# Two stacked depthwise convolutions on one core: rows to the halo without a scratch, Y's eviction amid its statistics, and SP's order around X's rows

## Chip, cores and metric

One NeuronCore of a Trainium2 chip. The metric is the device time of one execution in microseconds, lower is better.

## What is computed

The input x is (4, 96, 128, 128) in float32. Two stages follow each other, each adding to x a convolution of its group-normalized self; a group is 3 of the 96 channels of one image:

```python
def _gn(v, G=32, eps=1e-05):
    B_, C_, H_, W_ = v.shape
    g = v.reshape(B_, G, C_ // G, H_, W_)
    m = jnp.mean(g, axis=(2, 3, 4), keepdims=True)
    s = jnp.var(g, axis=(2, 3, 4), keepdims=True)
    return ((g - m) / jnp.sqrt(s + eps)).reshape(v.shape)

# stage 1: one 5x5 stencil per channel in effect (1x1, 3x3 and 5x5 depthwise, and the input, summed)
out = alpha[0] * x + alpha[1] * dw(x, w1, 0) + alpha[2] * dw(x, w3, 1) + alpha[3] * dw(x, w5, 2)
x = x + out(_gn(x))
# stage 2: one 3x3 stencil and a bias for all channels
x = x + (conv3x3(_gn(x), w) + b)
```

## The kernel before

**Units.** The 32 groups are worked on in 16 units of two groups; the stages are called X (5x5) and Y (3x3). Image rows lie on partitions: one group's image is cut into an upper and a lower half of 64 rows each, so that group 0 has partitions 0 to 63 and group 1 partitions 64 to 127, and the halves lie behind each other in a partition. A unit holds 4 images (batches), 3 channels and 2 halves of 128 columns per partition. `xt` keeps the float32 data of four pairs of units.

**Stages of a unit.** DVE takes statistics of the loaded data (`x_stats`, L727, and `y_stats`, L743, two `bn_stats` per batch). TensorE sums them over partitions (`mean_product`, L434, `var_product`, L444), DVE and ACT make scale and offset (`deviations` L645, `root` L529, `affine` L661). ACT writes the normalized unit twice, in float32 and as the fp16 high part `gn` (`normalize`, L533); POOL subtracts to get the fp16 low part (`low_part`, L861). TensorE convolves along the rows with banded 64x64 weights (`conv`, L383; a step is one tap with one weight part, four matmuls, one for each half and group; 15 steps per channel for X, 9 for Y). What crosses the border between the two halves of an image, two rows for X and one for Y, comes from a small product with `halo` as moving operand (`edge`, L423), the last of a channel (chunk). DVE evicts PSUM into `xt` (`evacuate`, L685); for Y's second half ACT copies the sums across partitions (`cross_over`, L556) and POOL adds them (`cross_add`, L873).

**The halo before.** `halo` holds, per group, 60 partitions for X (3 parts x 4 border rows x 5 taps) and 18 for Y (3 x 2 x 3): each border row shifted by each tap. `edges_out` (L203) writes the border rows of `gn` to a scratch in DRAM, eight transfers for X and four for Y; `edges_in` (L227) waits until they have landed and reads them into the halo with overlapping windows, two transfers. SP issues these, but for Y's last unit, where ACT does (L608).

**Order.** Nothing is scheduled at run time: each engine has its list and semaphores. In period j TensorE does X's unit j and then Y's unit j - 2 (L479 to L517); ACT and POOL normalize X's unit j + 1 and Y's j - 1; DVE evicts Y's j - 3 (rest), takes the statistics of X's j + 2, evicts X's j and takes Y's statistics of j (L815 to L836). SP's list (L347 to L363) is, in period j: Y's rows out (unit j - 2), three bands of weights (`load_band`), every second period two runs of weights (`save_pair`), Y's rows in, then the four batches of a bulk transfer (`in_and_out`, L332; two transfers per batch): loads of a pair of units in odd periods, stores in even ones. X's rows (unit j + 1) go out behind the second batch and in behind the third:

```python
in_and_out(j, (0, 1))
if j + 1 < NU:
    edges_out(sp, X, j + 1)
in_and_out(j, (2,))
if j + 1 < NU:
    edges_in(sp, X, j + 1)
in_and_out(j, (3,))
```

In the trace all of TensorE's tile products stand at L378, all evictions at L698, DVE's statistics at L642, SP's bulk loads and stores at L251 and L264, the bands at L304, the runs at L285, X's rows out at L216 and L217, Y's at L221 and L224, and rows in at L238.

Of the kernel before, what the change touches and what calls it, by code (L numbers as in the profile page):

```python
# [5 lines left out]
def preact_conv_stack(nc: bass.Bass, x: bass.AP, w1: bass.AP, w3: bass.AP, w5: bass.AP, alpha: bass.AP,  # L6
# [47 lines left out]
    with ctx:  # L54
# [7 lines left out]
        edge_dram = [nc.dram_tensor(f"edge_scratch{s}", [2, 2, 3, 2, FAR[s], ROW], fp16, kind="Internal").ap() for s in (X, Y)]  # L62
# [74 lines left out]
        edges_landed = [sem(f"edges_landed{s}") for s in "XY"]  # L137
# [57 lines left out]
        def halo_landed(n):  # L195

            return 32 * (n // 2 + 1)
# [5 lines left out]
        def edges_out(eng, s, i):  # L203

            p = i % 2
            pitch = gn[s][0:1, 0, 0, 0, 0, 0, :].ap[0][0]
            eng.wait_ge(lo_done[s], NB * (i + 1))
            if split(s, i):
                eng.wait_ge(lo_split_done[s], 2)
            eng.wait_ge(hi_done[s], NB * (i + 1))  # L210
            for side in range(2):
                if s == X:
                    for g in range(2):
                        row = R * g + (0, R - 2)[side]
                        src = gn[s][row:row + 2, p, :, 1 - side, :, :, :].rearrange("r h b c w -> r h (b c w)")
                        eng.dma_start(edge_dram[s][p, g, 0:2, side, :, :].rearrange("h r e -> r h e"), src).then_inc(edges_landed[s], 16)  # L216
                        eng.dma_start(edge_dram[s][p, g, 2, side, :, :], src[:, 0, :]).then_inc(edges_landed[s], 16)  # L217
                else:
                    row = (0, R - 1)[side]
                    src = gn[s][row:row + 1, p, :, 1 - side, :, :, :]  # L220
                    eng.dma_start(edge_dram[s][p, :, 0:2, side, 0, :],  # L221
                                  bass.AP(src.tensor, src.offset, [[R * pitch, 2], [2 * ROW, 2], [1, ROW]]))\
                       .then_inc(edges_landed[s], 16)
                    eng.dma_start(edge_dram[s][p, :, 2, side, 0, :],  # L224
                                  bass.AP(src.tensor, src.offset, [[R * pitch, 2], [1, ROW]])).then_inc(edges_landed[s], 16)

        def edges_in(eng, s, i):  # L227

            p = i % 2
            taps = TAPS[s]  # L230
            rows = 2 * FAR[s]
            n = 3 * rows * len(taps)
            eng.wait_ge(edges_landed[s], (128, 64)[s] * (i + 1))
            if i >= 2:
                eng.wait_ge(conv_done[s], 4 * CG * (i - 1))
            for g in range(2):
                src = edge_dram[s][p, g, 0, 0, 0:1, :]
                eng.dma_start(halo[s][R * g:R * g + n, p, :, :, :].rearrange("r b c w -> r (b c w)")[:, 0:EDGE],  # L238
                              bass.AP(src.tensor, src.offset + taps[0], [[ROW, 3 * rows], [1, len(taps)], [1, EDGE]]))\
                   .then_inc(halo_in[s][p], 16)  # L240
# [28 lines left out]
        def _(sp):  # L269
# [44 lines left out]
            edges_out(sp, X, 0)  # L314
# [6 lines left out]
            edges_in(sp, X, 0)  # L321
            save_pair(1, k_out)
            sp.wait_ge(halo_ones, 1)
# [23 lines left out]
            for j in range(PERIODS):  # L347
                y = j - LAG
                if 0 <= y < LAST:
                    edges_out(sp, Y, y)  # L350
                if 1 <= j < LAST:
                    load_band(j + 1)
                if j % 2 == 0 and 2 <= j < NU - 2:
                    save_pair(j // 2 + 1, k_out)
                if 0 <= y < LAST:
                    edges_in(sp, Y, y)
                in_and_out(j, (0, 1))
                if j + 1 < NU:
                    edges_out(sp, X, j + 1)
                in_and_out(j, (2,))  # L360
                if j + 1 < NU:
                    edges_in(sp, X, j + 1)
                in_and_out(j, (3,))  # L363
# [7 lines left out]
        def _(pe):  # L371
# [51 lines left out]
            def edge(s, i, c):  # L423

                if c == 0:
                    pe.wait_ge(halo_in[s][i % 2], halo_landed(i))
# [52 lines left out]
            for i in range(PERIODS):  # L479
# [21 lines left out]
                elif i < NU:  # L501
                    conv(X, i, 0, None, i + 2 if i > 2 else None)
                    conv(X, i, 1)
# [16 lines left out]
        def _(act):  # L520
# [70 lines left out]
            for j in range(2, NU + 1):  # L591
# [4 lines left out]
                if j + 1 < NU:  # L596
                    normalize(X, j + 1)
                    normalize(Y, j - 1, (0, 1, 2))
                    cross_over(y, 0)
                    normalize(Y, j - 1, (3,))  # L600
                    cross_over(y, 1)
                else:
# [5 lines left out]
            edges_out(act, Y, LAST)  # L608
            edges_in(act, Y, LAST)
# [8 lines left out]
        def _(dve):  # L618
# [124 lines left out]
            def y_stats(i):  # L743
                dve.wait_ge(evac_done[X], CG * (i + 1))
                for b in range(NB):
                    st = stats_of(Y, i, b)
                st.then_inc(stats_done, 1)
# [67 lines left out]
            for i in range(3, PERIODS):  # L815
                y = i - LAG
                evacuate(Y, y - 1, 1)
# [12 lines left out]
                if i < NU:  # L830
# [4 lines left out]
                    y_stats(i)  # L835
                evacuate(Y, y, 0)  # L836
            evacuate(Y, LAST, 1)
# [3 lines left out]
        def _(pool):  # L841
# [40 lines left out]
            pick_rows = pick_x[:, :, 0:HX].rearrange("k q (u s j t) -> k q u s j t", u=3, s=2, t=K5)  # L882
# [7 lines left out]
            for q, side, row in ((0, 1, 1), (1, 0, 3)):  # L890
                for u in range(3):
                    m = K5 if u == 2 else 0
                    at = 6 * u + 3 * side
                    pk = nc.gpsimd.tensor_copy(pick_y[:, q, at:at + 3], mid[:, row, m + 1:m + 4])
# [60 lines left out]
```

## Time and profile before

| | us |
|---|---|
| median of 2 runs | 422.85 (421.44 and 424.26) |
| profiled execution, its own time | 421.58 |
| its span in the profile | 419.8 |
| mean granted clock of TensorE | 0.917 |

Busy shares of the span are 76% for TensorE, 76% for DVE, 72% for ACT, 62% for POOL. A row of an engine's timeline gives start, duration, engine, line, operation, tiles and the number of instructions merged; an idle time just before stands at its end in brackets with what ended it. SPq and ACTq are the queues of SP and ACT that issue transfers; the duration of an issue is that of the issuing instruction, not that of the transfer.

### The profile page before, as it was taken

The page shows a single profiled execution, that of the slowest core. Times are in us where ns is not written, and L with a number is a line of the kernel's source. Part 1 is how long each engine was busy: PE and PEld are TensorE (multiplying, and loading weights), DVE is VectorE, ACT ScalarE, POOL GpSimd, SP SyncE. Part 2 cuts the span into 40 slices and gives each one's busy share as a digit, 9 for nine tenths or more (in the row PEclk, how much of TensorE's full clock was granted, in tenths as well). Part 3 has the DMA queues.
Part 4 walks back from the last instruction along what each step waited for, and adds up shares of the span by engine and source line. Part 5 has one row for each costly group of instructions (what it writes and reads, how often), then busy time and mean ns, then how long its engine had stood idle before and what let it go on. Part 6 is the DMA issues. An engine that isn't in the chain of part 4 may idle for free.

```text
span 419.8 us, 12579 instructions
## 1 busy us (share of the span) xinstructions
PE 318.3 (76%) x5206; PEld 272.2 (65%) x5206; DVE 318.6 (76%) x688; ACT 304.1 (72%) x372; POOL 262.2 (62%) x206
## 2 busy tenths in 40 slices
PE   2493859646979798879787789788897979897540
PEld 2372547536979677668676578676786769896320
DVE  7874989864898888778979687959688867699520
ACT  1317635099999998969997968979697969957220
POOL 6415325078778786858776857858586858756511
PEclk9997698886999999989999899989899989999685
DMA  7579494201886669676966788676876526602955
GB/s 154 159 201 245 128 225 116 72 5 45 203 206 167 184 192 217 174 196 187 225 181 170 208 207 218 189 196 173 207 190 190 144 91 167 193 18 52 277 149 150
DMA packets 113213, 70.01 MB, mean 167 GB/s; under 512 B 4732, under 2 KB 110084, under 8 KB 113156
## 3 DMA queue, kind: packets, MB, share of 16 engines
q1 hardware_dynamic: 106464, 65.90, 60.4%
q10 hardware_dynamic: 6692, 3.30, 3.1%
q8 instruction: 41, 0.67, 0.7%
q14 instruction: 16, 0.13, 0.1%
HBM read 41.10 MB, written 28.09 MB: 165 GB/s over the span
## 4 chain that ended last, share of the span: by engine, by line
SPq 42%; DVE 21%; DMA 13%; ACT 6%; issue 6%; PE 6%; ACTq 2%; POOL 1%; POOLq 0%; DVEq 0%
DVE xt L698 10%; SPq L238 8%; SPq L264 8%; DVE stats L642 7%; SPq L216 5%; PE ps L378 5%; DMA edge_scratch<-gnX 5%; SPq L251 5%; SPq L304 4%; SPq L221 3%; DMA xt<-in_x_dram 3%; SPq L217 3%; SPq L224 3%; ACT gn_f L552 3%; DMA edge_scratch<-gnY 2%
## 5 line engine op out<-in xcount | busy, mean ns | idle before, releaser
L378 PE MATMUL ps<-gnX,band 64*64 64x512 f16 x2880 | 187.3, 408 | 41.7 <-DVE xt L698 30.3
L378 PEld LDWEIGHTS ps<-gnX,band 64*64 64x64 f16 x2880 | 162.4, 189 | 61.7 <-issue 53.6
L698 DVE SCALAR_TENSOR_TENSOR xt<-ps,unscale,xt 128x512 f32<-128x512 f32 (+1 forms) x194 | 143.7, 748 | 46.3 <-PE ps L378 43.9
L868 POOL TENSOR_TENSOR gnX<-gn_f,gnX 128x768 f16<-128x768 f32 x60 | 92.7, 1545 | 55.4 <-ACT gnX L553 55.4
L642 DVE BATCH_NORM_STATS2 stats<-xt 128x6 f32<-128x384 f32 x256 | 121.2, 546 | 7.9 <-DMA xt<-in_x_dram 7.3
L552 ACT ACTIVATE gn_f<-xt,g_add,g_mul 128x768 f32<-128x768 f32 x120 | 122.1, 1017 | 5.0 <-DVE g_add L682 4.3
L378 PE MATMUL ps<-gnY,band 64*64 64x512 f16 x1728 | 107.7, 392 | 5.9 <-DVE xt L698 5.9
L868 POOL TENSOR_TENSOR gnY<-gn_f,gnY 128x768 f16<-128x768 f32 x60 | 92.7, 1545 | 31.1 <-ACT gnY L553 31.1
L378 PEld LDWEIGHTS ps<-gnY,band 64*64 64x64 f16 x1728 | 92.0, 187 | 16.8 <-issue 8.7
L877 POOL TENSOR_TENSOR xt<-xt,cross 128x512 f32<-128x512 f32 x47 | 61.6, 1312 | 51.8 <-ACT cross L562 51.6
L562 ACT ACTIVATE cross<-ps,unscale 64x512 f32<-64x512 f32 x94 | 64.2, 683 | 26.4 <-PE ps L378 24.8
L553 ACT ACTIVATE gnX<-xt,g_add,g_mul 128x768 f16<-128x768 f32 x64 | 64.6, 1014 | 1.1 <-DVE g_add L682 1.1
L553 ACT ACTIVATE gnY<-xt,g_add,g_mul 128x768 f16<-128x768 f32 x64 | 64.7, 1015 | 0.0
L531 ACT ACTIVATE std<-var,eps_t 128x8 f32<-128x8 f32 x19 | 5.7, 301 | 68.2 <-DVE var L665 68.2
L378 PE MATMUL ps<-haloX,halo_wX 60*64 60x512 f16 x192 | 19.1, 396 | 11.7 <-DMA haloX<-edge_scratch 11.7
L378 PE MATMUL ps<-haloY,halo_wY 35*64 35x512 f16 x192 | 19.2, 393 | 4.9 <-DMA haloY<-edge_scratch 4.8
L440 PE MATMUL ps_s<-stats,ones_mean 64*64 64x32 f32 x76 | 6.0, 228 | 19.7 <-DVE stats L642 17.8
L440 PEld LDWEIGHTS ps_s<-stats,ones_mean 64*64 64x64 f32 x76 | 6.2, 146 | 21.9 <-issue 12.8
L378 PEld LDWEIGHTS ps<-haloX,halo_wX 60*64 60x64 f16 x192 | 6.6, 108 | 15.8 <-DMA haloX<-edge_scratch 15.3
L649 DVE TENSOR_REDUCE ps_s<-ps_s 128x8 f32<-128x32 f32 x19 | 3.8, 198 | 15.7 <-PE ps_s L440 15.7
L378 PEld LDWEIGHTS ps<-haloY,halo_wY 35*64 35x64 f16 x192 | 7.4, 108 | 9.2 <-DMA haloY<-edge_scratch 7.0
L447 PEld LDWEIGHTS ps_s<-stats,ones_var 64*64 64x64 f32 x76 | 6.8, 166 | 6.0 <-DVE stats L658 4.2
(78 smaller groups left out, 97.3 us busy)
## 6 DMA issues: line engine op xcount, KB each, us to landing
out_dram<-xt SPq DMA_DIRECT2D x56, 384.0 KB, 4.8
xt<-in_x_dram SPq DMA_DIRECT2D x48, 384.0 KB, 5.8
band<-diag_scratch SPq DMA_DIRECT2D x48, 160.0 KB, 2.8
haloX<-edge_scratch SPq DMA_DIRECT2D x32, 185.2 KB
xt<-in_x_dram SPq DMA_DIRECT2D x20, 192.0 KB, 4.1
xt<-in_x_dram ACTq DMA_DIRECT2D x12, 192.0 KB, 4.0
out_dram<-xt SPq DMA_DIRECT2D x12, 192.0 KB, 3.7
haloY<-edge_scratch SPq DMA_DIRECT2D x30, 55.5 KB
```

The source lines that it names most:

```text
L216: eng.dma_start(edge_dram[s][p, g, 0:2, side, :, :].rearrange("h r e -> r h e"), src).then_inc(edges_landed[s], 16)
L238: eng.dma_start(halo[s][R * g:R * g + n, p, :, :, :].rearrange("r b c w -> r (b c w)")[:, 0:EDGE], bass.AP(src.tensor, src.offset + taps[0 ...
L251: eng.dma_start(xt[HALVES[g], m % NX, b, :, :, :, :].rearrange("p u c e w -> p (u c e) w"), x[b, c:c + 2 * CG, :, :].rearrange("c (e p) w ...
L264: eng.dma_start(out[b, c:c + 2 * CG, :, :].rearrange("c (e p) w -> p (c e) w", e=2), xt[HALVES[g], m % NX, b, :, :, :, :].rearrange("p u c ...
L378: mm = nc.tensor.matmul(ps[to, c, half, :], weights(rows, half), moving(rows, half), start=first, stop=last)
L552: nc.scalar.activation(gn_f[:, f_slot(s, i, b), :, :, :], src, ACT.Identity, **by)
L553: nc.scalar.activation(gn_hi[s][:, i % 2, :, b, :, PAD:PAD + W].rearrange("p e c w -> p c e w"), src, ACT.Identity, **by).then_inc(hi_done ...
L562: cr = nc.scalar.activation(cross[to, c, :, :].rearrange("p b w -> p (b w)"), ps[frm, c, 1, :], ACT.Identity, scale=unscale[frm, NU * CG:N ...
L642: st = nc.vector.bn_stats(stats[:, q_of(at, i) % 2, at, b, e, :], flat[:, SUB * e:SUB * (e + 1)])
L698: ev = nc.vector.scalar_tensor_tensor(out=here, in0=ps[frm, c, half, :].rearrange("h (b w) -> h b w", b=NB), scalar=unscale[rows, at:at + ...
L868: nc.gpsimd.tensor_tensor(gn_lo[s][:, i % 2, :, b, :, PAD:PAD + W].rearrange("p e c w -> p c e w"), gn_f[:, f_slot(s, i, b), :, :, :], gn_ ...
L877: nc.gpsimd.tensor_tensor(here, here, cross[:, c, :, :], ALU.add).then_inc(cross_added, 1)
```

## The change

`edge_scratch` and its semaphores go. `edges` takes the place of `edges_out` and `edges_in`: for each group, side, border row and part it issues one transfer from one partition of `gn` to the 5 (X) or 3 (Y) partitions of `halo` that hold this row's taps, which now lie 12 (X) or 6 (Y) partitions apart; 24 transfers for a unit of X and 12 for one of Y. The weights of the halo (`pick_x`, `pick_y`) are laid out to match. On SP, Y's rows are issued at one place, at the period's start, and X's behind three batches of the bulk transfer with one batch behind them. On DVE, Y's chunk 0 is evicted ahead of Y's statistics, chunk 1 between their second and third batch. On TensorE the mean and variance products of the statistics move later. On ACT two batches of Y's normalization move behind the cross copies of chunks 0 and 1.

```diff
-        def halo_landed(n):
-            return 32 * (n // 2 + 1)
+        def halo_landed(s, n):
+            return 192 * FAR[s] * (n // 2 + 1)
...
-        def edges_out(eng, s, i):
+        def edges(eng, s, i):
             p = i % 2
+            taps = TAPS[s]
+            near = 2 * FAR[s]
             eng.wait_ge(lo_done[s], NB * (i + 1))
             if split(s, i):
                 eng.wait_ge(lo_split_done[s], 2)
             eng.wait_ge(hi_done[s], NB * (i + 1))
...
             if i >= 2:
                 eng.wait_ge(conv_done[s], 4 * CG * (i - 1))
             for g in range(2):
...
+                for side in range(2):
+                    for j in range(FAR[s]):
+                        q = FAR[s] * side + j
+                        row = R * g + (R - FAR[s]) * side + j
+                        for u in range(3):
+                            at = R * g + near * u + q
+                            src = gn[s][row:row + 1, p, u % 2, 1 - side, :, :, :]
+                            to = halo[s][at:at + 1, p, :, :, :]
+                            eng.dma_start(bass.AP(to.tensor, to.offset, [[3 * near * to.ap[0][0], len(taps)], [1, EDGE]]),
+                                          bass.AP(src.tensor, src.offset + taps[0],
+                                                  [[src.ap[0][0], 1], [1, len(taps)], [1, EDGE]]))\
+                               .then_inc(halo_in[s][p], 16)
...
-            edges_out(sp, X, 0)
+            sp.wait_ge(halo_ones, 1)
+            edges(sp, X, 0)
             sp.wait_ge(k_last_out, 16)
...
             load_band(1)
-            edges_in(sp, X, 0)
             save_pair(1, k_out)
-            sp.wait_ge(halo_ones, 1)
...
                 if 0 <= y < LAST:
-                    edges_out(sp, Y, y)
+                    edges(sp, Y, y)
...
-                if 0 <= y < LAST:
-                    edges_in(sp, Y, y)
-                in_and_out(j, (0, 1))
+                in_and_out(j, (0, 1, 2))
                 if j + 1 < NU:
-                    edges_out(sp, X, j + 1)
-                in_and_out(j, (2,))
-                if j + 1 < NU:
-                    edges_in(sp, X, j + 1)
+                    edges(sp, X, j + 1)
                 in_and_out(j, (3,))
...
-                    conv(X, i, 0, None, i + 2 if i > 2 else None)
-                    conv(X, i, 1)
+                    conv(X, i, 0, None, i + 2 if i > 2 else None, 12, None)
+                    conv(X, i, 1, None, i + 2 if i > 2 else None, None, 7)
...
-                    normalize(Y, j - 1, (0, 1, 2))
+                    normalize(Y, j - 1, (0,))
                     cross_over(y, 0)
-                    normalize(Y, j - 1, (3,))
+                    normalize(Y, j - 1, (1,))
                     cross_over(y, 1)
+                    normalize(Y, j - 1, (2, 3))
...
-            edges_out(act, Y, LAST)
-            edges_in(act, Y, LAST)
+            edges(act, Y, LAST)
...
-            def y_stats(i):
+            def y_stats(i, batches=range(NB)):
                 dve.wait_ge(evac_done[X], CG * (i + 1))
-                for b in range(NB):
+                for b in batches:
                     st = stats_of(Y, i, b)
-                st.then_inc(stats_done, 1)
+                if b == NB - 1:
+                    st.then_inc(stats_done, 1)
...
-                evacuate(Y, y - 1, 1)
+                if i == LAG + 1 or i > NU:
+                    evacuate(Y, y - 1, 1)
...
-                    y_stats(i)
                 evacuate(Y, y, 0)
+                if i < NU:
+                    y_stats(i, (0, 1))
+                    evacuate(Y, y, 1)
+                    y_stats(i, (2, 3))
```

## Rows read from the trace of the kernel before

**Rows 1.** The page, chain that ended last, by engine: share of the span.

```profile
SPq 42%; DVE 21%; DMA 13%; ACT 6%; issue 6%; PE 6%; ACTq 2%; POOL 1%; POOLq 0%; DVEq 0%
```

**Rows 2.** Chain of waits from 110 to 326 us, by line: share of it.

```profile
by line: SPq L238 15.8%; SPq L264 15.6%; SPq L216 10.4%; DMA edge_scratch<-gnX 9.8%; SPq L251 9.4%; SPq L304 7.1%; issue 6.3%; SPq L221 5.8%; SPq L217 5.6%; SPq L224 5.5%; SPq L285 2.8%; DMA edge_scratch<-gnY 2.3%; DMA haloX<-edge_scratch 2
```

**Rows 3.** Timeline of SP over two periods: start us, duration us, queue, line, transfer.

```profile
146.10 1.07 SPq L221 DMA_DIRECT2D edge_scratch<-gnY  x1
...
149.14 0.49 SPq L224 DMA_DIRECT2D edge_scratch<-gnY  x1
...
151.71 1.61 SPq L238 DMA_DIRECT2D haloY<-edge_scratch  x2
...
156.92 0.70 SPq L216 DMA_DIRECT2D edge_scratch<-gnX  x1
...
159.54 0.25 SPq L217 DMA_DIRECT2D edge_scratch<-gnX  x1
159.83 1.30 SPq L251 DMA_DIRECT2D xt<-in_x_dram  x2
163.81 1.67 SPq L238 DMA_DIRECT2D haloX<-edge_scratch  x2
...
167.05 0.58 SPq L221 DMA_DIRECT2D edge_scratch<-gnY  x1
...
168.83 0.49 SPq L224 DMA_DIRECT2D edge_scratch<-gnY  x1
...
171.33 1.58 SPq L285 DMA_DIRECT2D diag_scratch<-diag  x2
173.83 1.52 SPq L238 DMA_DIRECT2D haloY<-edge_scratch  x2
...
179.82 1.48 SPq L216 DMA_DIRECT2D edge_scratch<-gnX  x1
...
184.12 0.26 SPq L217 DMA_DIRECT2D edge_scratch<-gnX  x1
...
185.87 2.75 SPq L238 DMA_DIRECT2D haloX<-edge_scratch  x2
...
190.17 1.31 SPq L221 DMA_DIRECT2D edge_scratch<-gnY  x1
```

**Rows 4.** Issues of a line: count, duration in ns min/median/max, first and last start.

```profile
L217 SPq DMA_DIRECT2D edge_scratch<-gnX x64: 239/258/1181, 24.4 to 356.0; - x64
L224 SPq DMA_DIRECT2D edge_scratch<-gnY x30: 494/518/1683, 71.1 to 375.3; - x30
L238 SPq DMA_DIRECT2D haloX<-edge_scratch x32: 772/820/1433, 30.4 to 359.1; - x32
```

**Rows 5.** Windows: length; PE, PEld, DVE, ACT, POOL busy us; clock, DMA share, GB/s.

```profile
92.40:95.70 3.30, 0.00 (x0) 0.00 (x0) 0.00 (x0) 3.30 (x5) 2.76 (x2) 0.50 0.09 23
102.40:104.40 2.00, 2.00 (x43) 2.00 (x40) 1.90 (x7) 1.96 (x3) 0.88 (x2) 1.00 0.05 19
205.50:227.40 21.90, 18.21 (x326) 15.60 (x324) 18.20 (x39) 20.27 (x25) 17.12 (x12) 1.00 0.78 202
```

**Rows 6.** Timelines of DVE and TensorE (PE) within one period.

```profile
211.73 1.02 DVE L642 BATCH_NORM_STATS2 stats<-xt 128x6 f32<-128x384 f32 x2 [1.18 <-DMA xt<-in_x_dram]
214.22 6.90 DVE L698 SCALAR_TENSOR_TENSOR xt<-ps,unscale,xt 128x512 f32<-128x512 f32 x9 [1.47 <-PE ps L378]
...
204.90 0.49 PE L378 MATMUL ps<-gnX,band 64*64 64x512 f16 x4 [2.31 <-DVE xt L698]
...
214.14 3.46 PE L378 MATMUL ps<-gnX,band 64*64 64x512 f16 x60
```

**Rows 7.** Timelines of ACT's queue and TensorE at the tail.

```profile
391.84 1.19 ACTq L221 DMA_DIRECT2D edge_scratch<-gnY  x1
...
395.36 1.71 ACTq L224 DMA_DIRECT2D edge_scratch<-gnY  x1
...
405.52 1.50 PE L378 MATMUL ps<-haloY,halo_wY 35*64 35x512 f16 x12 [3.95 <-DMA haloY<-edge_scratch]
```

More of the change, by code:

```diff
@@ L61, in preact_conv_stack @@
         diag_dram = nc.dram_tensor("diag_scratch", [NK, WIN, RUN], fp16, kind="Internal").ap()
-        edge_dram = [nc.dram_tensor(f"edge_scratch{s}", [2, 2, 3, 2, FAR[s], ROW], fp16, kind="Internal").ap() for s in (X, Y)]
         k_w1 = sb("k_w1", [NK, 1])
@@ L136, in preact_conv_stack @@
         stored = [sem(f"stored{r}") for r in range(NX)]
-        edges_landed = [sem(f"edges_landed{s}") for s in "XY"]
         halo_in = [[sem(f"halo_in{s}{p}") for p in range(2)] for s in "XY"]
@@ L193, in crossed_to @@
             return sum(crossed(n, c) for n in range(i + 1) for c in range(CG))
-        def halo_landed(n):
-            return 32 * (n // 2 + 1)
+        def halo_landed(s, n):
+            return 192 * FAR[s] * (n // 2 + 1)
         def split(s, i):
             return (s, i) in ((X, 0), (Y, LAST))
-        def edges_out(eng, s, i):
+        def edges(eng, s, i):
             p = i % 2
-            pitch = gn[s][0:1, 0, 0, 0, 0, 0, :].ap[0][0]
+            taps = TAPS[s]
+            near = 2 * FAR[s]
             eng.wait_ge(lo_done[s], NB * (i + 1))
@@ L210, in edges_out @@
             eng.wait_ge(hi_done[s], NB * (i + 1))
[L211 to L233, printed above, removed]
             if i >= 2:
@@ L236, in edges_in @@
             for g in range(2):
[L237 to L240, printed above, removed]
+                for side in range(2):
[10 more added lines that the diff above has]
+                               .then_inc(halo_in[s][p], 16)
         def load_unit(eng, n, b, done):
@@ L425, in edge @@
                 if c == 0:
-                    pe.wait_ge(halo_in[s][i % 2], halo_landed(i))
+                    pe.wait_ge(halo_in[s][i % 2], halo_landed(s, i))
                 def used(rows):
@@ L881, in _ @@
             pool.wait_ge(k_step, 14)
-            pick_rows = pick_x[:, :, 0:HX].rearrange("k q (u s j t) -> k q u s j t", u=3, s=2, t=K5)
+            pick_rows = pick_x[:, :, 0:HX].rearrange("k q (t u s j) -> k q u s j t", u=3, s=2, t=K5)
             for q, side, js, rows in ((0, 1, 2, 0), (1, 1, 1, 0), (2, 0, 1, 4), (3, 0, 2, 3)):
@@ L892, in _ @@
                     m = K5 if u == 2 else 0
-                    at = 6 * u + 3 * side
-                    pk = nc.gpsimd.tensor_copy(pick_y[:, q, at:at + 3], mid[:, row, m + 1:m + 4])
+                    at = 2 * u + side
+                    pk = nc.gpsimd.tensor_copy(pick_y[:, q, at:HY:6], mid[:, row, m + 1:m + 4])
                 pk.then_inc(picks_ready, 1)
```

## Prediction

> **What bounds the kernel now.** I read the page's chain first: 42% of the span lies on SP's queue, twice DVE's share [rows 1]. SP computes nothing; it issues transfers, so its order and the time that one issue takes are the question. The chain of waits cut to 110:326 shows which lines: SP's row lines (L216, L217, L221, L224, L238) hold 43% of these 216 us, the flights of the rows to the scratch another 12%, the bulk lines L264 and L251 25%, the bands 7% [rows 2]. From about 111 us, where the paired loads set in, to 326, where the stores thin out, SP runs almost without a pause, and TensorE, DVE and ACT follow it.
>
> Two periods of SP show its budget, from Y's rows at 146.10 to those at 190.17, 44.1 us [rows 3]. The stretches that belong to the rows, first start to last end: Y out 3.53, Y in 1.61, X out 2.87, X in 1.67, Y out 2.27, Y in 1.52, X out 4.56, X in 2.75; together 20.8 us for 32 issues. Twice SP also waits until rows have reached the scratch, 161.13 to 163.81 and 172.91 to 173.83, 3.6 us. Everything else (16 bulk issues, six bands, one pair of runs, gaps) is 44.1 - 20.8 - 3.6 = 19.7 us.
>
> The compute engines have room. In the window 205.50:227.40 (21.9 us) TensorE is busy 18.21, DVE 18.20, ACT 20.27 by durations that overlap each other, at the full clock of 1.00; the DMA share is 0.78 [rows 5]. In that same period TensorE waits 2.31 us for DVE's eviction of Y's first chunk at its start, DVE 1.18 for loaded data and 1.47 for TensorE's products [rows 6].
>
> **The change, part by part.**
>
> *Rows on SP.* Out go, per two periods, the 20.8 us of issues and the 3.6 us of waits: 24.4 us. In come 24 transfers for X and 12 for Y in each period, 72 per two periods. Each has one source partition, five pieces (X) or three (Y) of 3.1 KB, SBUF on both sides, which no row of before shows. The bounds are the issues of the nearest lines [rows 4]: L217 (two pieces, neighbouring partitions) 0.239 at least and 0.258 in the median; L224 (two pieces of the same size, partitions 64 apart) 0.494 and 0.518; L238 (60 pieces, overlapping windows, into the very halo tile) 0.772 and 0.820. So neither bytes nor pieces set it, the shape does, and I don't know which trait. I take L217: like the new one it has few pieces and leaves neighbouring rows at one place of SBUF. The gap behind an issue is 0.04 us or a little more (159.79 to 159.83 [rows 3]); I take 0.05. So 72 x 0.31 = 22.3 us, and two periods cost 19.7 + 22.3 = 42.0 us, 2.1 less. The decision hangs on this one number: 24.4 / 72 - 0.05 = 0.29 us is where nothing is won.
>
> Part of what is removed is not the rows' own cost. Directly behind bulk transfers a row issue takes 1.48 or 1.07 us in place of 0.26 or 0.5 [rows 3]: the queue is full, and whatever is issued next stands. Against 16 X issues at 0.31 and 8 Y issues at 0.57, the out stretches hold 7.43 - 4.96 and 5.80 - 4.56 us of it, and the two X-in stretches differ by 1.08: 4.8 us per two periods. With six bulk issues ahead of X's rows it can come back at their head. I let none of it return in the likeliest case, since 24 small issues in a row (7.4 us) give the queue time to drain before the last two bulk issues and Y's rows, and half or all of it in a rival.
>
> *How often.* 111 to 326 is 215 us, 4.9 such pairs (9.8 periods): 4.9 x 2.1 = 10 us. Later periods carry few bulk transfers; SP waits for the engines there, and I count nothing.
>
> *Order on SP.* X's rows are moved behind the third batch, so they start some 1.3 us later (two bulk issues, 159.83 to 161.13 [rows 3]), but nothing is left to wait for behind them; the round trip through the scratch took 4.0 us from the end of the last row out to the first row in (159.79 to 163.81). X's halo is due at the 24th of these issues, 7.4 us after the first; before, from the first row out to the end of the rows in, it was 156.92 to 165.48, 8.6 us [rows 3]. So the halo comes no later. Queued behind X's rows are only the last batch and the next Y rows.
>
> *Eviction order, statistics and scale products.* DVE does the same instructions; Y's chunks 0 and 1 are evicted ahead of and amid Y's statistics, which takes the 2.31 us wait from TensorE's start [rows 6]. The statistics end later, so the mean product moves to the 13th step of X's first chunk and the variance product to the 8th step of the second: ten steps lie between them, where there were six. A step is four matmuls, 3.46 / 60 each [rows 6], so 0.23 us a step and 0.92 more that DVE waits ahead of the affine. Against that DVE's 1.47 for products and its 1.18 for data can go: 21.9 - 1.47 - 1.18 + 0.92 = 20.2 us per period. That lies below SP's 42.0 / 2 = 21.0: hidden behind SP, worth nothing now. If SP were faster it would be the next floor: 1.7 us x 9.8 periods = 17 us instead of 10.
>
> *ACT's order.* Y's last batch comes one pair of cross copies later, and with it the low part that Y's rows wait for on SP. SP comes to Y's rows only behind its bulk issues (167.05 and 190.17 [rows 3]), and no wait for a low part shows in its chain [rows 2]; nothing. Queued behind that wait, should it appear, are the bands and the next bulk.
>
> *The two ends.* At the start X's first rows take 24 x 0.31 = 7.4 us on SP in place of some 4.5 (X out 2.87 and X in 1.67 [rows 3]); what stands behind them there (bands, a unit's loads) is 3 us later at worst, and I count nothing. At the tail Y's last rows are issued by ACT, where the first of four issues took 1.19 us and the last 1.71, all four 391.84 to 397.07, and TensorE was held 3.95 us until 405.52 [rows 7]. From 397.07 to 405.52 are two flights and two issues of some 0.8, so a flight is 3.4 us. Twelve issues at 0.31 land at 399 and the 3.95 us are won; at the pace of the four, 1.31 with its gap, they land at 411 and 5.5 are lost. At 0.85 it is 405: I count nothing and keep both ends.
>
> *Sum.* The profiled execution took 421.6 us (span 419.8). 421.6 - 10 = 411.6. The median of the two runs, 422.85, is 1.3 above the profiled one, so **412 us** against 422.85.
>
> **Rivals.**
>
> *The issue costs what L224 or L238 cost.* At 0.50 two periods take 19.7 + 72 x 0.55 = 59.3 us, 15.2 more; 4.9 x 15.2 = 74 and some 10 in the later periods, where SP would then bind too: about 506 us. At 0.80 it is 80.9 us per two periods and about 610. For it: windows that step by one element and an odd number of pieces stand in L238 too. Against: the halo loads have 18 and 60 pieces and a scratch in DRAM as their source. It decides from 0.29 us on. Chance 0.12, slower.
>
> *One partition gives its rows out slowly.* X's eight out transfers (24 pieces) alone in 92.40:95.70 kept the DMA engines busy 0.09 x 16 x 3.3 = 4.8 us, 0.20 a piece; Y's four (12 pieces) in 102.40:104.40 0.05 x 16 x 2.0 = 1.6 us, 0.13 a piece [rows 5]. X's two simultaneous pieces come from neighbouring partitions, Y's from partitions 64 apart: two readers side by side got 2 x 3.1 / 0.20 = 31 KB/us. If five readers of one partition share that, a transfer of X lasts 0.50 us, one of Y 0.30, 15.6 us per period on the engines that carry them, beside the 0.78 x 21.9 = 17.1 us that they are busy now (rows included, under 2): some 31 us if nothing overlaps, 9 more a period, 505 us; if sources on different sides overlap by half, 23, 433 us. I take 455. Against: the pieces in a backlog need not run side by side. Chance 0.14, slower. The Trainium skill, SBUF — State Buffer, Door 1: The DMA port swizzle, has such a rule: four neighbouring partitions share one port, and a load into four partitions got 27.6 GB/s. By it a transfer of X would take 0.57 us by estimate; the windows' 31 KB/us agrees with such a limit roughly, but is too coarse (shares in hundredths) to prove it.
>
> *The backlog returns.* Half of the 4.8 us per two periods back gives 44.4, no gain: 423; all of it 46.8, 2.7 more, 436. For it: the queue's stalls follow bulk bytes, which stay the same. Against: fewer places where a row follows bulk. Chance 0.20, mostly no change.
>
> **How the numbers follow.** Forecast 0.50, own range 402 (DVE's floor and the tail's gain) to 419 (tail's loss and some backlog); better than that 0.04; backlog 0.20; slow partition 0.14; dear issue 0.12. Leaving out the 0.04 below 402, the dear issue and the upper third of the slow partition, about 0.2, the range is 402 to 460. About 2% is what a measurement of this kernel can tell from no change, here 414.4 and 431.3. Faster: 0.04 and four fifths of the forecast, 0.44. Slower: dear issue, nearly all of the slow partition, a little backlog, 0.27. Same 0.29.
>
> **What would show it.** In the profile after: the median of the new row issue (0.26 right, 0.5 wrong); SP's stretch from one Y row to the next but one near 42 us; no wait of SP for a row's landing; TensorE's wait for DVE at a period's start gone; X halo waits of TensorE small. If the halo waits grow while SP's issues stay short, the slow partition is the cause; if SP's first row issue behind bulk takes several us, the backlog. A time under 402 would mean that SP stopped being the bound.

## The result and the profile after

The changed kernel took 647.2 us in the median (645.8 to 649.3) against 420.9 for the kernel before on the same chip: a ratio of 1.543 with a 95% interval of [1.539, 1.548]. Medians are of all runs; ratios leave out the runs that lie over 1.5% above the fastest of their kernel. The forecast, 412 us with a range of 402 to 460, was wrong, in sign too.

The page of the changed kernel: span, busy time of the engines, and the chain that ended last by engine and by line.

```profile
span 647.2 us, 12886 instructions
PE 348.2 (54%) x5206; PEld 263.5 (41%) x5206; DVE 320.0 (49%) x688; ACT 305.5 (47%) x372; POOL 259.6 (40%) x206
SPq 61%; PE 11%; DVE 10%; issue 6%; DMA 5%; ACT 2%; ACTq 2%; POOL 1%; POOLq 0%; DVEq 0%
SPq L221 49%; PE ps L356 10%; SPq L235 7%; DVE stats L620 4%; SPq L248 4%; DVE xt L676 3%; DMA haloX<-gnX 2%; SPq L288 2%; DMA xt<-in_x_dram 2%; ACTq L221 2%; DVE gn_f L691 1%; ACT gnX L531 1%; DMA haloY<-gnY 1%; ACT gn_f L530 1%; POOL gnX L851 0%
```

SP's share of that chain rose from 42% [rows 1] to 61%, and 49% of the span is one line, L221, the new row issue. DVE, ACT and POOL are busy as long as before (the page gave 318.6, 304.1 and 262.2); they only wait longer. The durations of that line's issues (min/median/max in ns) stand beside [rows 4]:

```profile
L221 SPq DMA_DIRECT2D haloX<-gnX x384: 646/646/1488, 24.4 to 585.6; - x192
L221 SPq DMA_DIRECT2D haloY<-gnY x180: 642/642/1447, 97.0 to 605.1; - x180
L221 ACTq DMA_DIRECT2D haloY<-gnY x12: 665/712/1755, 618.1 to 629.4; - x12
```

Minimum and median are one number: 0.646 us for five pieces, 0.642 for three, on SP from the first issue (24.4 us, with the queue empty) to the last. So this is a fixed price and not a queue's pressure, which only the maxima show. Two periods of SP's timeline, the counterpart of [rows 3]:

```profile
212.87 9.56 SPq L221 DMA_DIRECT2D haloY<-gnY  x12
...
224.45 7.18 SPq L235 DMA_DIRECT2D xt<-in_x_dram  x6
231.74 17.05 SPq L221 DMA_DIRECT2D haloX<-gnX  x24
248.84 1.37 SPq L235 DMA_DIRECT2D xt<-in_x_dram  x2
250.32 8.73 SPq L221 DMA_DIRECT2D haloY<-gnY  x12
...
262.76 8.21 SPq L248 DMA_DIRECT2D out_dram<-xt  x6
271.09 17.40 SPq L221 DMA_DIRECT2D haloX<-gnX  x24
288.60 1.37 SPq L248 DMA_DIRECT2D out_dram<-xt  x2
290.08 9.57 SPq L221 DMA_DIRECT2D haloY<-gnY  x12
```

From 212.87 to 290.08 are 77.2 us where the kernel before took 44.1. Rows: 9.56 + 17.05 + 8.73 + 17.40 = 52.7 us for 72 issues, 0.73 each. The issue itself with a gap of 0.04 is 0.69; the first 24, which start at 24.40 with nothing ahead of them, took 17.02 us, 0.71 each. Everything else: 77.2 - 52.7 = 24.5.

TensorE's timeline (idle time before in brackets) and the waits of the whole span (us in total, times, longest) show who pays:

```profile
212.94 1.07 PE L356 MATMUL ps<-haloX,halo_wX 60*64 60x512 f16 x8 [19.67 <-DMA haloX<-gnX]
213.79 5.45 PE L356 MATMUL ps<-gnX,band 64*64 64x512 f16 x60
...
250.43 1.06 PE L356 MATMUL ps<-haloX,halo_wX 60*64 60x512 f16 x8 [15.35 <-DMA haloX<-gnX]
```

```profile
DVE xt L676 <- PE ps L356: 234.5, 42, 17.6
...
PE ps L356 <- DMA haloX<-gnX: 226.5, 16, 19.7
ACT cross L540 <- PE ps L356: 223.5, 15, 20.1
```

In each of 16 units TensorE waits 5 to 20 us for X's halo, over 11 in all but three, and 226.5 us in all; DVE and ACT wait behind it. The span grew by 227.4 us. The 60 products behind such a wait also take 5.45 us in place of 3.46 [rows 6]: behind the 15.35 us of idle time the granted clock is 0.50 from 250.60 to 255.00, the lower of its two levels (1.2 GHz), where it was 1.00 from 214.14 to 217.60 in the kernel before. The mean granted clock fell from 0.917 to 0.779. From Y's first rows to ACT's first rows at the tail were some 71.1 to 391.84 [rows 4, 7] and they are 97.0 to 618.1 now: 200 of the 227 us lie in these 15 periods, 26 ahead of them (three X units' rows at 17 us each), 1 behind.

### The profile page after: what moved, and what is told of

It is laid out like the page before. It is cut to its first block, busy times and chain, and to the rows that moved or that the text cites. A ratio compares the mean times of both kernels' runs of the same rounds, so it can differ in the third digit from the quotient of the medians.

```text
span 647.2 us, 12886 instructions
## 1 busy us (share of the span) xinstructions
PE 348.2 (54%) x5206; PEld 263.5 (41%) x5206; DVE 320.0 (49%) x688; ACT 305.5 (47%) x372; POOL 259.6 (40%) x206
## 4 chain that ended last, share of the span: by engine, by line
SPq 61%; PE 11%; DVE 10%; issue 6%; DMA 5%; ACT 2%; ACTq 2%; POOL 1%; POOLq 0%; DVEq 0%
SPq L221 49%; PE ps L356 10%; SPq L235 7%; DVE stats L620 4%; SPq L248 4%; DVE xt L676 3%; DMA haloX<-gnX 2%; SPq L288 2%; DMA xt<-in_x_dram 2%; ACTq L221 2%; DVE gn_f L691 1%; ACT gnX L531 1%; DMA haloY<-gnY 1%; ACT gn_f L530 1%; POOL gnX L851 0%
## 5 line engine op out<-in xcount | busy, mean ns | idle before, releaser
L356 PE MATMUL ps<-gnX,band 64*64 64x512 f16 x2880 | 207.8, 442 | 21.8 <-issue 10.0
L356 PEld LDWEIGHTS ps<-gnX,band 64*64 64x64 f16 x2880 | 157.1, 194 | 70.7 <-issue 62.4
L356 PE MATMUL ps<-haloX,halo_wX 60*64 60x512 f16 x192 | 23.3, 557 | 226.5 <-DMA haloX<-gnX 226.5
L620 DVE BATCH_NORM_STATS2 stats<-xt 128x6 f32<-128x384 f32 x256 | 123.3, 546 | 18.8 <-DMA xt<-in_x_dram 18.3
L356 PEld LDWEIGHTS ps<-haloX,halo_wX 60*64 60x64 f16 x192 | 4.9, 129 | 233.4 <-DMA haloX<-gnX 232.5
L356 PEld LDWEIGHTS ps<-gnY,band 64*64 64x64 f16 x1728 | 87.3, 188 | 20.5 <-issue 7.0
L356 PE MATMUL ps<-haloY,halo_wY 35*64 35x512 f16 x192 | 17.1, 395 | 9.0 <-DMA haloY<-gnY 8.7
L356 PEld LDWEIGHTS ps<-haloY,halo_wY 35*64 35x64 f16 x192 | 5.9, 108 | 14.6 <-DMA haloY<-gnY 12.4
L643 DVE TENSOR_REDUCE var<-ps_s 128x8 f32<-128x64 f32 x19 | 4.3, 224 | 14.2 <-PE ps_s L425 14.2
```

The lines of the kernel that those rows point to most:

```text
L356: mm = nc.tensor.matmul(ps[to, c, half, :], weights(rows, half), moving(rows, half), start=first, stop=last)
L620: st = nc.vector.bn_stats(stats[:, q_of(at, i) % 2, at, b, e, :], flat[:, SUB * e:SUB * (e + 1)])
```

## Experiments

**1. Rows alone, order alone.** The first kernel has only the new rows and SP's order; DVE, TensorE's products and ACT stay as before. The second has only the new order on DVE, TensorE and ACT, with the scratch and SP's list of before (DVE's part of its edit):

```diff
 # second kernel
-                evacuate(Y, y - 1, 1)
+                if i == LAG + 1 or i > NU:
+                    evacuate(Y, y - 1, 1)
...
-                    y_stats(i)
                 evacuate(Y, y, 0)
+                if i < NU:
+                    y_stats(i, (0, 1))
+                    evacuate(Y, y, 1)
+                    y_stats(i, (2, 3))
```

> The kernel before with the rows straight to the halo and SP's new order alone; eviction order, ACT's order and the places of the statistics' products as before. Theory 1 (SP's 36 row issues per period, each 0.65 us and 0.04 between, set the period): within 2% of the kernel after, 634 to 660 us, SP's share of the chain about 60%. Theory 2 (the new eviction order does the harm: TensorE waits in the middle of a chunk for the statistics): near the kernel before, 415 to 450 us.

> The kernel before with DVE's new eviction order, ACT's order and the new places of the mean and variance products alone; the rows still go through the scratch. Theory 1 of the prediction (DVE's order is hidden behind SP): 412 to 424 us. Theory 2 (the order does the harm): over 450 us. A third view (TensorE's wait for DVE at a period's start was worth its length): 16 periods with up to 2 us less, 395 to 405 us.

Rows alone: 645.4 us (one run) against 420.6. The order alone: 432.9, a ratio of 1.040 [1.027, 1.054]. So the rows with SP's order make the whole loss, and the order on the other engines, which I had counted at nothing, loses 4% on the kernel before: 12 us by the medians, 17 by the ratio. That interval begins not far above the 2% from which a change of this kernel is told from none, but three kernels of experiment 4 that share DVE's and TensorE's new order come to ratios of 1.039 to 1.066 as well. Waits of this kernel between 98 and 340 us, and then two of the kernel before in the same stretch:

```profile
PE ps L378 <- DMA haloX<-edge_scratch: 26.6, 10, 3.9
ACT cross L562 <- PE ps L378: 16.9, 9, 4.2
DVE var L666 <- PE ps_s L447: 9.5, 11, 0.9
```

```profile
PE ps L378 <- DMA haloX<-edge_scratch: 11.7, 8, 2.9
SPq L238 <- DMA edge_scratch<-gnX: 12.3, 6, 2.7
```

TensorE hardly waits for DVE at a period's start any more (1.5 us in two times, 22.9 in eleven before), but for X's halo, ten times 2.7 us (11.7 us in eight times before). That SP brings the halo no sooner is the likely reason, not a shown one. DVE's wait ahead of the variance is 0.86 us a period (9.5 / 11); since the kernel before had 4.9 us of it in four times, only some 0.4 us a period were added, not the 0.92 that I had worked out.

**2. What an issue costs by its form.** No convolution, the output zeros: series of eight transfers on SP, each series on an empty queue. Two kernels of some twenty series.

> Not the stack at all: one core issues 22 forms of small transfers on SP, eight of each on an empty queue, then stores zeros as the output; the number of interest is the duration of the issue by form. Theory A (an odd number of pieces is dear): 5 and 3 pieces 0.65 us, 2, 4, 8 and 16 pieces 0.25 to 0.3, whatever the partition step. Theory B (rows that lie several partitions apart in SBUF are dear): steps of 12, 6 and 64 at 0.5 or more, step 1 at 0.25 also with 5 pieces. Theory C (overlapping windows of one partition are dear): windows 0.65, rows of different partitions 0.25 with the same count. Theory D (the queue, not the issue: the engines that carry rows of one partition are slow and the issue waits for them): the first issues of each eight 0.25, only the later ones 0.65, and pieces of 64 elements cheap.

> No convolution at all, the output is zeros: twenty series of eight transfers on SP, each series on an empty queue, to find which trait makes the 0.25 us that two neighbouring SBUF rows to DRAM took. Theory 1a, the price hangs on SBUF as destination: every form into SBUF 0.55 us or more, every one into DRAM from neighbouring rows about 0.25, also with 3, 4, 5, 6, 16 or 64 rows. Theory 1b, it hangs on an even or small number of pieces: 2 rows 0.25 into SBUF from DRAM too, 3 and 5 rows to DRAM over 0.45. Theory 1c, it hangs on a common start or on neighbouring rows: the step of two partitions 0.45, start at partition 62 0.25. Ten pieces from two rows into the halo: 0.58 if pieces don't matter, about 1.0 if the 1.02 us of the merged rows was the issue's own and not a full queue.

Some of the first kernel's series (min/median/max ns; `rows` and `halo` lie in SBUF, `scratch` in DRAM). In order: two neighbouring rows to DRAM; two rows 64 partitions apart to DRAM; five windows of one row to five halo partitions 12 apart, the changed kernel's form; two windows; five pieces of one row that do not overlap; two rows to two partitions; five windows to DRAM; the five-window form with 128 bytes a piece:

```profile
L57 SPq DMA_DIRECT2D scratch<-rows x8: 233/253/317, 43.7 to 45.8; - x8
...
L60 SPq DMA_DIRECT2D scratch<-rows x8: 457/458/621, 47.1 to 50.8; - x8
...
L66 SPq DMA_DIRECT2D halo<-rows x8: 646/646/760, 58.2 to 63.2; - x8
...
L78 SPq DMA_DIRECT2D halo<-rows x8: 563/563/608, 85.6 to 89.9; - x8
...
L87 SPq DMA_DIRECT2D halo<-rows x8: 653/653/654, 105.2 to 110.1; - x8
...
L90 SPq DMA_DIRECT2D halo<-rows x8: 568/569/657, 112.3 to 116.7; - x8
...
L102 SPq DMA_DIRECT2D scratch<-rows x8: 646/646/699, 139.0 to 143.9; - x8
...
L111 SPq DMA_DIRECT2D halo<-rows x8: 659/660/702, 162.2 to 167.2; - x8
```

And of the second: two rows two partitions apart to DRAM; 16 neighbouring rows to DRAM; 64 of 128 bytes each; five rows; two rows from DRAM into the halo; ten windows of two neighbouring rows to ten halo partitions:

```profile
L69 SPq DMA_DIRECT2D scratch<-rows x8: 543/543/712, 53.7 to 58.0; - x8
...
L75 SPq DMA_DIRECT2D scratch<-rows x8: 311/420/420, 64.8 to 67.9; - x8
...
L78 SPq DMA_DIRECT2D scratch<-rows x8: 510/596/597, 70.0 to 74.4; - x8
...
L84 SPq DMA_DIRECT2D scratch<-rows x8: 248/295/301, 80.2 to 82.5; - x8
...
L90 SPq DMA_DIRECT2D halo<-scratch x8: 223/253/256, 90.3 to 92.3; - x8
...
L102 SPq DMA_DIRECT2D halo<-rows x8: 604/1236/1275, 111.1 to 118.3; - x8
```

The new form costs 0.646 us on an idle queue, as in the kernel. My price of 0.25 is that of one family only: SBUF on one side and DRAM on the other, with neighbouring partitions, in either direction, odd and even, 2 to 16 rows (0.25 to 0.42; 64 rows to DRAM take 0.60). Two rows that are not neighbours take 0.46 to 0.55, SBUF on both sides 0.56 to 0.71, and five windows of one row 0.65 to DRAM too: the price of two rows at least nearly doubles. That windows overlap is not needed for it, since five pieces of one row without overlap took 0.653 from SBUF to SBUF; to DRAM no series separates overlap from the single source partition. The size of a piece has no part in it. So of the first kernel's theories A fell (two windows are not cheap) and D fell (the first of eight issues costs as much as the last, and short pieces as much as long ones), while B and C each name one dear trait. Of the second's, 1a fell (DRAM into SBUF is cheap) and 1b fell (five neighbouring rows are cheap); 1c holds for DRAM only.

**3. Bytes, count of issues, size of an issue.** The changed kernel with each piece cut to 64 elements; the changed kernel with two parts of the rows in place of three; and a kernel with the old order on DVE, TensorE and ACT and X's rows behind two batches, in which X's two neighbouring rows go in one transfer of ten pieces (the edits in the main; the last is written out):

```diff
 # pieces                       # two parts
-  [1, len(taps)], [1, EDGE]]   -  for u in range(3):
+  [1, len(taps)], [1, 64]]     +  for u in range(2):
 # merged rows of X: 12 issues a unit
+  eng.dma_start(bass.AP(to.tensor, to.offset, [[wide, 10], [1, EDGE]]),
+                bass.AP(src.tensor, src.offset + taps[0], [[pitch, 2], [1, 5], [1, EDGE]]))
```

> The kernel after with all its 36 row transfers per period, but each piece cut to 64 of its 1580 elements (128 bytes; the rest of X's halo is zero, so the border rows' product is not the reference's). Theory 1 (the issue itself costs 0.65 us whatever it moves): 635 to 650 us, median of the row issue 0.64 to 0.66. Theory D (one partition gives its rows out slowly and the issue waits for it): the issue falls to 0.25 to 0.3 us and the time to 405 to 430.

> The changed kernel without the third part of the rows (the second copy of the high part), whose halo rows hold other values: 24 issues on SP per period where there are 36; every issue that is left has the shape that it had. Theory 1, SP's time is issues times about 0.69 us (0.646 and a gap of 0.04): 12 x 0.69 = 8.3 us less in each of some 16.4 periods, about 136 us off 647, so 510 us, and the two-period stretch of SP goes from 77.2 to about 60.6 us. Rival, the rows' own transfers (pieces, partitions) or the rest of SP's list set the pace: the time falls by less than a third of that, over 600 us.

> The kernel before with straight rows in another cut: X's two neighbouring border rows go in one transfer of ten pieces, 12 issues for a unit of X in place of 24, Y's 12 issues as in the changed kernel; the eviction order is that of before. The same bytes and the same pieces move as in the changed kernel. Theory 1, the count of issues sets the time: an issue from four rows took 0.58 us in the series on an empty queue, so per period 12 x 0.62 + 12 x 0.69 = 15.7 us where there were 24.8, 9.1 us less in each of some 16.4 periods, 150 us off 647: about 495 us, and still far above the kernel before, whose 16 issues cost 12.2 us a period. Rival, the number of pieces or of readers of one partition sets it: 640 us as with 24.

These are one run each. Short pieces: 646.4 us, no change, so a slow partition is not the cause. Two parts: 519.4, where 510 was expected; SP's two periods go from 201.23 to 262.19, 61.0 us. The time follows the count of issues. Merged rows: 573.3, neither the 495 of the count nor the 640 of the pieces. In the kernel the ten-piece issue took 1.02 us in the median:

```profile
L217 SPq DMA_DIRECT2D haloX<-gnX x192: 617/1016/1929, 24.1 to 509.1; - x192
```

In the series on an empty queue (L102 above) the first three took about 0.6 us and the others 1.25 each. So SP seems held there by the transfers: ten pieces of 3.16 KB in 1.25 us are 25 KB/us out of two neighbouring partitions. The Trainium skill, SBUF — State Buffer, Door 1: The DMA port swizzle, gives 27.6 GB/s for four neighbouring partitions that share a port; this series comes close to it, but can't tell the side of the rows from that of the halo. The changed kernel's five pieces per 0.69 us are 23 KB/us, just under it: by these numbers, argued and not shown, the slow partition would have been next, and a cheaper issue of this form might have won little.

**4. What bounded the kernel before?** Four kernels try to relieve SP's list of before: the bands issued by POOL; X's rows out one batch earlier; the same with the new order; and the new order with X's rows ahead of the whole bulk transfer. A fifth takes ACT's part out of the new order.

```diff
 # bands                                 # out earlier
-  if 1 <= j < LAST:                     -  in_and_out(j, (0, 1))
-      load_band(j + 1)          # SP    +  in_and_out(j, (0,))
+      load_band(pool, j + 1)    # POOL     edges_out(sp, X, j + 1)
                                         -  in_and_out(j, (2,))
                                         +  in_and_out(j, (1, 2))
                                            edges_in(sp, X, j + 1)
```

> The kernel before with one thing moved: the three bands of weights of each period are issued by POOL, ahead of X's low part, and not by SP. If SP's issues are the bound of the kernel before: 1.9 us less of 22 us a period on SP in some 9.8 periods, about 18 us less, of which part is lost to the next floor (20.2 us a period for DVE): 405 to 412 us against 421. If POOL's issue or the wait for the band is late for TensorE, or POOL's own work is delayed: 421 or more.

> The kernel before, scratch, eviction order and all, with one thing moved on SP: X's rows go out behind the first batch of the bulk transfer and not behind the second, so that two batches (2.6 to 4.3 us) lie between X's rows out and in, where one lay. Theory, in the kernel before SP waits for the round trip through the scratch and not for its issues: the 12.3 us in which SP waited for X's rows to land (six times between 98 and 340 us) shrink to under 4, and the time falls by 5 to 12 us, to 409 to 416 against 421. Rival, the bulk transfer that now comes later, or X's rows not being ready at that place, eats it: 419 to 425.

> The same move of X's rows on SP, with the new order on DVE, TensorE and ACT (which alone took 433 us against 421). If that order lost because TensorE came sooner to a halo that SP brought no sooner, the earlier rows give most of it back and the floor of DVE, 20.2 us a period, can be used: 400 to 415 us. If it lost by ACT's and TensorE's own waits: 425 to 433.

> As the one before, with X's rows out ahead of the first batch and in behind the second, so that two batches lie between and two behind. If TensorE's wait for X's halo is the loss of the new order: another 1.3 us a period sooner, up to 10 us faster than with the rows behind the first batch. If X's rows are not ready there, SP waits for POOL's low part and the time rises: over 425 us.

> The kernel before with the new order on DVE and the later products on TensorE, but ACT's old order (three batches of Y ahead of the first cross copy). The scratch and SP's list stay. With ACT's new order as well the time was 433 against 421. Theory a, ACT's early cross copies, which wait for TensorE, delay Y's normalization and with it Y's rows: without them the loss of 12 us shrinks to under 4, at most 425 us. Theory b, the loss is TensorE's, which reaches X's border product sooner and waits there for a halo that SP brings at the same time as before, and loses clock: 430 to 435 us as with all of it.

Bands on POOL: 426.4, ratio 1.016 [1.009, 1.024]. SP's two periods went up to 46.9 us (143.88 to 190.79) although six bands left it: the time that they had taken became waiting, as ahead of Y's rows in:

```profile
168.14 0.50 SPq L225 DMA_DIRECT2D edge_scratch<-gnY  x1
168.68 1.56 SPq L299 DMA_DIRECT2D diag_scratch<-diag  x2
173.93 1.53 SPq L239 DMA_DIRECT2D haloY<-edge_scratch  x2
```

Between 98 and 340 us SP waited 29.3 us in eleven times for Y's rows to land, against 0.8 in one before. The way through the scratch itself took longer, too: 5.3 us here from the end of Y's rows out to the rows in (168.64 to 173.93), 4.5 us before with the bands between them (169.32 to 173.83 [rows 3]). Why is not shown; bands that POOL issues and that share the DMA engines may have a part.

X's rows earlier: 426.4, 1.011 [1.003, 1.018], within 2% and so no change. SP's waits for X's rows, 12.3 us in the kernel before, went, and this came:

```profile
SPq L238 <- DMA edge_scratch<-gnY: 15.4, 5, 3.4
```

So SP's pause moved from X's rows to Y's, and taking one cause out of SP's list did not shorten the period. With the new order: 437.1 (1.039) with the rows one batch earlier, where TensorE's wait for X's halo rose to 35.7 us in ten times (26.6 with the order alone), so the earlier rows did not shorten that wait; and 449.5 (1.066) with the rows first. There DVE waited 28.8 us for loaded data in eight times (2.4 in three before): bulk that stands behind rows comes late. None of them beats the kernel before.

The order without ACT's part: 445.5, 1.063 [1.054, 1.072], so theory a fell: without ACT's new order the loss is larger (1.040 with it), and that part does not cause it. Theory b had the wrong place: in this kernel TensorE does not wait for the halo between 98 and 340 us, but 2.6 us at each period's start for ACT's cross copy, and in eight of ten cases the 48 products behind that wait take 4.3 to 4.6 us. The first kernel of experiment 5, without such a wait, needs 2.81. The two lines, one from each trace (granted clock 0.62 in the first stretch, 1.00 in the second):

```profile
213.15 4.56 PE L378 MATMUL ps<-gnX,band 64*64 64x512 f16 x48 [2.60 <-ACT cross L562]
```

```profile
204.44 2.81 PE L356 MATMUL ps<-gnX,band 64*64 64x512 f16 x48
```

**5. The forecast's budget.** One part of the rows alone is 24 issues per two periods, 17.5 us by the rates above: with the 24.5 us of everything else this gives SP the 42.0 us that the forecast had, though the forecast made them up of 22.3 and 19.7. A third of the bytes move. With the new order and with the old one; and with a single row issue per unit, to see the floor.

```diff
-  for u in range(3):
+  for u in range(1):
```

> The changed kernel with only the first of the three parts of the rows, whose other halo rows hold other values: 8 issues for a unit of X and 4 for one of Y, 24 per two periods. At the 0.73 us that an issue took there with its stalls they cost 17.5 us, and with the 24.5 us of everything else SP's two periods are 42.0 us, the budget that the prediction assumed. Theory 1, only the price of the issue was wrong: 405 to 415 us. Rival, the new eviction order loses by itself even with a halo that comes straight: 425 to 435 us, and then the step that called it hidden was a second error.

> The same cut of the rows to the first part, with the eviction order, ACT's order and the products' places of the kernel before. If SP's 42 us per two periods set the time, as the prediction had it, the same 405 to 415 us as with the new order. If the old order's wait of TensorE for DVE (2.3 us a period) shows once the scratch is gone, some 5 us more than with the new order; if the new order is the loser, 10 to 20 us less.

> The changed kernel with a single row issue for each unit, the rest of the halo holding other values: SP is far below every other engine (24.5 + 3 us per two periods). What is left is the floor that the prediction put at 20.2 us a period by DVE, 402 us in all. Theory: 395 to 405 us. Rival, another chain between the engines sets the new order's period (ACT's cross copies, the statistics' products, the bulk transfers): 415 us or more, and then no price of the issue would have brought the forecast.

New order: 420.6 us against 417.6, 1.007 [1.002, 1.012]. Old order: 415.0, 0.994 [0.990, 0.999]. One row: 406.7, 0.973 [0.966, 0.980]. By the 2% that tell a change of this kernel from none, the first two are no change, and the third lies barely beyond. SP's two periods with the old order, without bands, runs and the last bulk issues:

```profile
167.02 2.88 SPq L221 DMA_DIRECT2D haloY<-gnY  x4
...
173.62 8.09 SPq L248 DMA_DIRECT2D out_dram<-xt  x6
181.84 6.64 SPq L221 DMA_DIRECT2D haloX<-gnX  x8
...
190.05 4.10 SPq L221 DMA_DIRECT2D haloY<-gnY  x4
...
196.16 6.59 SPq L235 DMA_DIRECT2D xt<-in_x_dram  x6
202.86 5.89 SPq L221 DMA_DIRECT2D haloX<-gnX  x8
...
210.42 2.87 SPq L221 DMA_DIRECT2D haloY<-gnY  x4
```

They take 43.4 us, rows 19.5 and everything else 23.9. With the new order they take 44.5 (168.97 to 213.42), and SP is off the front: L221 holds 13% of the chain between 110 and 326 us, against 37%. Two waits of the new order between 98 and 340 us:

```profile
PE ps L356 <- DMA haloX<-gnX: 27.0, 10, 4.7
SPq L248 <- DVE xt L676: 7.3, 8, 1.3
```

TensorE waits 27.0 us for X's halo in ten times (5.4 in five with the old order), and SP waits for DVE's evictions before it may store (not at all with the old order). These waits suggest a ring in which each waits for the other; that it sets the time is not shown. With one row per unit TensorE's waits for X's halo are gone, and the period is 20.8 us (TensorE's first product of Y at 192.87 and 213.64).

## Why the prediction was wrong, step by step

**The price of an issue** is the step that failed. I took L217, since "like the new one it has few pieces and leaves neighbouring rows at one place of SBUF"; measured, the new issue takes 0.646 us in place of 0.26, on an empty queue and in the kernel. The form shares with L217 only the source tile. It differs in two traits that cost: SBUF on both sides, and several pieces out of one partition. 0.69 with its gap in place of 0.31 is 0.38 x 72 = 27.4 us per two periods. The break-even of 0.29 us and the rival "dear issue" had the mechanism right; it got 0.12, though its own argument pointed at windows (L238 has them too), and windows are dear in the series, overlap or not. Of the three lines in [rows 4] two cost 0.5 or more, and the third was taken.

**The backlog** is a second error. I took 4.8 us per two periods of stalls out and let none return. Everything else was 19.7 us before and is 24.5 after, and 23.9 in experiment 5, where the rows cost 19.5, less than the 22.3 that I had assumed: the stalls moved into the row of six bulk issues (8.09 and 6.59 us), and the first rows behind them add 52.7 - 72 x 0.69 = 3.0. Sum: 27.4 + 4.8 + 3.0 = 35.2, which is 77.2 - 42.0. With 72 issues at my 0.31, 22.3 us, and some 24 of everything else, SP's two periods would have taken 46 us, more than the 44.1 of before. That is the rival of the backlog at its full size (46.8 us, 436 in all); no run has this price. Experiment 5, at 43.4 and 44.5 us, came out as no change. So a right price alone would not have brought 412.

**How often.** I multiplied by 4.9 pairs (9.8 periods), the stretch in which SP was full before. At 38 us a period SP has no pause of over 0.5 us from 119 to 606 us, some 14 periods, and none from 24 to 109 us either. The rival's working with an issue of 0.65 gives 421.6 + 4.9 x 26.0 + 10 = 559, 88 us short, for this and for the backlog.

**The halo.** "7.4 us after the first" issue became 17.05 us; the transfers themselves were quick, since TensorE's halo product starts at 250.43, 1.6 us after the end of the last issue at 248.79.

**The eviction order** was costed at nothing behind SP. In the changed kernel this holds (645.4 without it, 647.2 with it), but only because SP had become far slower. At the forecast's SP budget it costs 5.6 us (420.6 against 415.0, ten runs each, 417.7 to 425.3 and 411.5 to 417.3), and on the kernel before 12 to 17. I had looked at who waits for whom on DVE and TensorE, and not at what TensorE meets when it comes earlier: a halo and a cross copy that are not there yet.

**SP as the bound.** The chain's 42% was right for what happens when SP gets slower, and wrong as a promise when it gets faster: six bands off SP brought no gain, because SP had issued them while rows were in flight, and the rows' way grew longer as well. What I called SP's list was partly a round trip with work laid into its pauses.

**What held:** the budget read from SP's two periods; the tail, where ACT's first row to TensorE's halo product is 14.8 us after 13.7 before, inside the bounds of -4 and +5.5; and that no slow partition set the time. The floor of 20.2 us a period came close by luck: 20.8 was measured (406.7 in place of 402), but the chain there runs over ACT (about half of it between 110 and 326 us) and POOL (a third), with under 1% on DVE.

**Still open:** what sets the period of the kernel before. With the bands off SP, and with X's rows out earlier, the time did not fall (1.016 and 1.011), and I did not find which combination of SP, bulk and halo would have to move at once. Why the new order loses on that kernel is open as well.

## What to carry to other kernels

Price a transfer's issue by a row of the same form (memory on both sides, steps of both, windows), and where the trace has none, forecast from the dearest neighbour or leave the sign open; a few pieces are no form. When a queue sets the pace, multiply its new cost by all periods that it will bind, not by those that it binds now. Before taking work off a queue, look whether that work stands in a pause of its own waiting.

## What the runs showed of the hardware

An issue on SP, on an empty queue, costs 0.25 us for two neighbouring SBUF rows to DRAM or back, and 0.42 for 16. Two rows that are not neighbours cost 0.46 to 0.55 to DRAM, and all forms with SBUF on both sides 0.56 to 0.71, but for the ten pieces below. Five windows cost 0.646 with 3,160 bytes a piece and 0.660 with 128. Two neighbouring rows cost 0.253 to DRAM and 0.569 to SBUF. Ten pieces out of two neighbouring partitions go at 25 KB/us, and from the fourth issue of a series on SP takes 1.25 us for each. A TensorE that had waited 15 us for its halo went on at a granted clock of 0.50.
